# Apply stage of a quantised self attention: small products between pairs of heads split into parts, two PSUM banks with an order each, and the norm's rows and the value integers moved to GpSimd

**Profile.** How to read it: one execution, slowest core, us unless ns; L and a number is a source line. 1 busy time by engine, 2 the same in 40 slices (tenths; PEclk the granted TensorE clock), 3 DMA queues, 4 the chain that set the end, 5 groups by cost and what they waited for, 6 DMA issues and landing times. The chain is left out here.

```text
span 942.4 us, 15006 instructions; the slowest of 8 cores (919.2 to 942.4 us)
## 1 busy us (share of the span) xinstructions
PE 805.8 (86%) x5400; PEld 456.8 (48%) x5400; DVE 500.9 (53%) x978; ACT 440.5 (47%) x945; POOL 195.8 (21%) x392
## 2 busy tenths in 40 slices
PE   4998889999887799988688777989988899689875
PEld 3555432333323344444444434666756566457653
DVE  3667475888606776786577734125334413441621
ACT  0221246888846666773056673104725310580450
POOL 1003264566204000100366520010010001001000
PEclk9999955999957789999789996999999999688997
DMA  8300000000000000000500000220024223200000
GB/s 235 72 1 1 0 1 2 1 2 2 2 1 1 1 1 1 1 2 0 211 35 1 2 1 16 95 74 16 1 74 172 78 71 93 64 1 1 1 1 14
DMA packets 10135, 31.76 MB, mean 34 GB/s; under 512 B 2768, under 2 KB 6384, under 8 KB 9296
## 3 DMA queue, kind: packets, MB, share of 16 engines
q1 hardware_dynamic: 9776, 29.34, 9.6%
q10 hardware_dynamic: 288, 1.48, 0.6%
HBM read 30.48 MB, written 0.33 MB: 33 GB/s over the span
## 5 line engine op out<-in xcount | busy, mean ns | idle before, releaser
L1685 DVE TENSOR_REDUCE max_all<-units 128x4 f32<-128x1024 f32 (+1 forms) x120 | 143.5, 1200 | 40.7 <-PE units L1527 20.2
L1657 ACT ACTIVATE l0s_statistics_E<-units,scalars 128x512 f32<-128x512 f32 x160 | 105.4, 688 | 33.9 <-PE units L1552 32.8
L1972 ACT ACTIVATE l0s_apply_E<-units,scalars 128x1024 f32<-128x1024 f32 x80 | 87.4, 1117 | 30.0 <-PE units L1866 30.0
L1552 PE MATMUL units<-l0s_statistics_shifted,arena 32*128 32x256 bf16 x320 | 66.8, 307 | 10.0 <-ACT l0s_statistics_E L1657 9.9
L2054 DVE TENSOR_SCALAR l0s_apply_E_int<-l0s_apply_E 128x1024 bf16<-128x1024 f32 x80 | 54.9, 687 | 30.5 <-ACT l0s_apply_E L1972 30.4
L1657 ACT ACTIVATE l0c_statistics_E<-units,scalars 120x512 f32<-120x512 f32 x80 | 50.7, 684 | 24.8 <-PE units L1549 24.8
L1565 PE MATMUL units<-l0s_statistics_E,l0s_statistics_ones 128*32 128x256 f32 x640 | 61.5, 464 | 0.8 <-ACT l0s_statistics_E L1657 0.8
L1177 PE MATMUL units<-l0s_wqkv_sb,project_turned 128*128 128x320 f32 x192 | 58.9, 451 | 1.5 <-DVE project_turned L1024 1.5
L167 PE MATMUL units<-ident_sb 128*128 128x128 f32 x212 | 31.4, 310 | 19.9 <-DMA ident_sb<-in_ident 11.2
L1177 PEld LDWEIGHTS units<-l0s_wqkv_sb,project_turned 128*128 128x128 f32 x192 | 35.5, 195 | 20.8 <-issue 9.7
L1894 PE MATMUL units<-l0s_apply_E_int,l0s_apply_V 128*32 128x256 bf16 x320 | 34.8, 302 | 12.5 <-DVE l0s_apply_E_int L2054 8.9
(11 more groups left out here) (383 smaller groups left out, 1593.2 us busy)
## 6 DMA issues: line engine op xcount, KB each, us to landing
arena<-in_l0f_w SPq DMA_DIRECT2D x1, 3840.0 KB, 13.2
weights<-in_l1f_w SPq DMA_DIRECT2D x1, 3840.0 KB, 13.2
x_sb<-in_x SPq DMA_DIRECT2D x1, 1920.0 KB, 18.3
arena<-in_l0f_w SPq DMA_DIRECT2D x1, 1600.0 KB, 16.3
weights<-in_l1f_w SPq DMA_DIRECT2D x1, 1600.0 KB, 16.3
arena<-in_l_wo SPq DMA_DIRECT2D x1, 1600.0 KB, 7.4
l0s_wqkv_sb<-in_l0s_wqkv ACTq DMA_DIRECT2D x1, 1440.0 KB, 9.7
weights<-in_l1s_wo SPq DMA_DIRECT2D x1, 800.0 KB, 5.2
```

What stands on the lines that cost most here:

```text
L1552: return nc.tensor.matmul(exp_bank(i * U + u)[0:key_parts, n * N:(n + 1) * N], k_of(i, j, r, k * 128, k * 128 + key_parts), shifted[r:r + ...
L1657: nc.scalar.activation(E[0:key_parts, m % E_UNITS, 0:cols], exp_bank(m)[0:key_parts, 0:cols], ACT.Exp, scale=S[0:key_parts, SCORE:SCORE + ...
L1685: nc.vector.tensor_reduce(G.max_all[:, i * HALVES:(i + 1) * HALVES, AT_ONCE * p:AT_ONCE * (p + 1)] .rearrange("p t h -> p h t"), scores_of ...
L1972: nc.scalar.activation(E[0:kk, n % BUFFERS], unit(n)[0:kk, :, 0:KT * N], ACT.Exp, scale=S[0:kk, SCORE:SCORE + 1]).then_inc(exp_ready.sem, 1)
```

**Starting point.**

| what | value |
|---|---|
| time, median of 3 runs | 934.76 us (929.62 to 937.26) |
| the profiled execution's own time | 944.23 us |
| its span on the slowest core (core 5) | 942.4 us; the cores span 919.2 to 942.4 us |
| TensorE busy in the span | 805.8 us (86%) |
| VectorE, ScalarE, GpSimd busy | 500.9, 440.5, 195.8 us |
| apply phase of `l0s` in the trace | from 285.25 us to 452.1 us |

**Computes.**

```python
B, N, C, H, M, CC = (8, 256, 320, 20, 77, 192)
def fq_sym(x, bits=8):
    qmax = 2.0 ** (bits - 1) - 1.0
    delta = jnp.maximum(jnp.max(jnp.abs(x)), 1e-08) / qmax
    q = jnp.clip(jnp.round(x / delta), -qmax - 1.0, qmax) * delta
...
def attention(x, ctx, Wq, Wk, Wv, Wo, bo, heads):
    q = fq_sym(x @ Wq)
    k = fq_sym(ctx @ Wk)
    v = fq_sym(ctx @ Wv)
...
    scores = jnp.einsum('bhnd,bhmd->bhnm', q, k) * dh ** (-0.5)
    w = jax.nn.softmax(scores, axis=-1)
    w = fq_zero(w)
    out = jnp.einsum('bhnm,bhmd->bhnd', w, v)
...
    return out @ Wo + bo
h = attention(layer_norm(x, ln1_g, ln1_b), layer_norm(x, ln1_g, ln1_b), Wq1, Wk1, Wv1, Wo1, bo1, heads)
x = x + h
h = attention(layer_norm(x, ln2_g, ln2_b), ctx, Wq2, Wk2, Wv2, Wo2, bo2, heads)
```

**Change tried.**

- `out` and `Q`, each 3 products over parts of the channels, are no longer made as blocks of 3 after one pair: each product (a piece) is put after a pair of its own. A piece of `out` waits only for its own part of the copied outputs.
- Each of the two banks has an order of its own: the first rows' products use one, the second rows' the other.
- The queries are turned in two pieces (4 tiles and 1) instead of three, as transposes that write bf16 to PSUM, and ScalarE copies 1024 columns and 256.
- `xT` lies two batches behind the scores instead of one, and `Q` three instead of two. The loop after the last pair has 3 rounds instead of 2. The turned rows and the outputs have two buffers each; the turned rows lie in the store of weights that are no longer used.
- The rows of the layer norm and the value integers (from the second batch on) are computed by GpSimd instead of VectorE.
- VectorE's other work is placed anew: at step 0 of a batch the maximum of the projected queries, the first two turned parts, one addition of rows and the norm's statistics; at step 5 an addition; at step 6 the last turned part.

```diff
@@ -976,34 +980,34 @@
...
-    def __getitem__(self, m):
-        return self.tiles[m % 2]
-
-    def wait_free(self, pe, m):
-        if m >= 2:
-            pe.wait_ge(self.empty[m % 2], m // 2)
-
-    def wait_filled(self, eng, m):
-        eng.wait_ge(self.fill[m % 2], m // 2 + 1)
-
-    def wait_read(self, eng, m):
-        eng.wait_ge(self.empty[m % 2], m // 2 + 1)
-
-    def filled(self, m):
-        return self.fill[m % 2], 1
-
-    def read(self, m):
-        return self.empty[m % 2], 1
+    def __getitem__(self, use):
+        return self.tiles[use[0]]
+
+    def wait_free(self, pe, use):
+        if use[1]:
+            pe.wait_ge(self.empty[use[0]], use[1])
...
-        oT = P.sb("oT", [128, 3, N])
+        oT = P.sb("oT", [128, 2 if own_kv else 1, 3, N])
...
-        CHUNKS = [(0, 1), (2, 3), (4,)]
-        USES = {1: [("q", 1)], 2: [("out", 0)], 3: [("q", 2)], 4: [("out", 1)], 5: [("Q", 0)], 6: [("q", 0)],
-                7: [("Q", 1)], 8: [("xT", 0), ("xT", 1)]}
+        CHUNKS = [(0, 1, 2, 3), (4,)]
+        THIRDS = (0, 1, 2)
+        PIECES = {1: [("q", 1, 0), ("Q", 1, 2)], 2: [("out", 0, 0), ("Q", 1, 0)], 3: [("out", 0, 1), ("Q", 1, 1)],
+                  4: [("out", 0, 2)], 5: [("xT", 1, 0)], 6: [("q", 0, 0), ("Q", 0, 0)],
+                  7: [("out", 1, 0), ("Q", 0, 1)], 8: [("out", 1, 1), ("Q", 0, 2)], 9: [("out", 1, 2), ("xT", 0, 0)]}
         if not own_kv:
-            USES = {1: USES[1], 2: USES[2], 3: USES[3], 4: USES[4]}
-        LAG = {("q", 0): -1, ("q", 1): 0, ("q", 2): 0, ("Q", 0): 2, ("Q", 1): 2}
+            PIECES = {1: [("q", 1, 0)], 2: [("out", 0, k) for k in THIRDS], 4: [("out", 1, k) for k in THIRDS]}
+        ORDER_OF = {"q": lambda c: (0,), "xT": lambda c: (0,), "out": lambda c: THIRDS,
+                    "Q": lambda c: ((0, 1, 2), (2, 0, 1))[c]}
+        BANK_OF = {("q", 0): 1, ("q", 1): 0}
+        LAG = {("q", 0): -1, ("q", 1): 0, ("xT", 0): 2, ("xT", 1): 2, ("Q", 0): 3, ("Q", 1): 3}
+        DRAIN = 3 if own_kv else 1
         batch_of = lambda i, kind, c: i - LAG.get((kind, c), 1)
...
+                    if 0 <= batch < batches and k == ORDER_OF[kind](c)[0]:
+                        bank = BANK_OF.get((kind, c), c)
+                        use[batch, kind, c] = bank, used[bank]
+                        used[bank] += 1
...
-            norm = TurnedNorm(P, G.qw["l0c_gb"], 1)
+            free = G.qw["l0s_wqkv"][:, :, :].rearrange("p k c -> p (k c)")[:, 0:2 * 3 * N]
+            norm = TurnedNorm(P, G.qw["l0c_gb"], 2, store=free.rearrange("p (a k n) -> p a k n", a=2, n=N))
...
+        def value_integers(ops, i, s):
+            kp = key_tiles[0]
+            out = V[0:kp, i % 2, :, :].rearrange("p t (m s a r) -> p (t m) s a r", s=2, a=2, r=SLOT)
+            src = v_scaled[0:kp, :].rearrange("p (m s a d) -> p m s a d", s=2, a=2, d=DH)
+            return ops.tensor_scalar(out[:, :, s, :, s * DH:(s + 1) * DH], src[:, :, s], MAGIC, None, ALU.subtract)
...
+                def values(i):
+                    scaled_values(i)
+                    if i >= 2:
+                        g.wait_ge(*pv_done.at(i - 2, PAIRS))
+                    g.wait_ge(*v_scaled_ready.at(i, 1))
+                    for s in range(2):
+                        last = value_integers(nc.gpsimd, i, s)
+                    last.then_inc(v_ready.sem, 1)
+
+                def normalise(i):
+                    norm.gpsimd(g, i)
+                    if i >= 1:
+                        banks.wait_filled(g, use[i - 1, "xT", 0])
+                        banks.wait_filled(g, use[i - 1, "xT", 1])
+                    norm.rows_normalised(g, nc.gpsimd, i)
+
+                scaled_values(0)
...
-                for i in range(batches):
-                    if i + 1 < batches:
-                        values(i + 1)
-                    if own_kv:
-                        norm.gpsimd(g, i)
+                if own_kv:
+                    for i in range(batches + 2):
+                        if i >= 2:
+                            normalise(i - 2)
+                        if i + 1 < batches:
+                            values(i + 1)
...
-                def bank_use(i, kind, c):
+                def piece(i, kind, c, k):
                     if (i, kind, c) not in use:
                         return
-                    m = use[i, kind, c]
-                    banks.wait_free(pe, m)
+                    at, order = use[i, kind, c], ORDER_OF[kind](c)
+                    if k == order[0]:
+                        banks.wait_free(pe, at)
                     if kind == "q":
                         if (i, c) == (1, 0):
                             pe.wait_ge(rest_shifts_ready, 1)
                         for n, j in enumerate(CHUNKS[c]):
                             for t in range(HALVES):
-                                last = nc.tensor.matmul(banks[m][:, n * N + t * 128:n * N + (t + 1) * 128],
-                                                        int_rows(G, i, t)[:, j * 128:(j + 1) * 128],
-                                                        G.ident_bf16[:, :], start=True, stop=True)
+                                last = nc.tensor.transpose(
+                                    banks[at].bitcast(BF16)[:, n * N + t * 128:n * N + (t + 1) * 128],
+                                    int_rows(G, i, t)[:, j * 128:(j + 1) * 128], G.ident_bf16[:, :])
                     elif kind == "out":
-                        pe.wait_ge(*o_copied.at(i, O_TILES))
-                        for k in range(O_TILES):
-                            last = nc.tensor.matmul(banks[m][:, 0:C], oT[:, k, c * 128:(c + 1) * 128], wo[:, k, :],
-                                                    start=k == 0, stop=k == O_TILES - 1)
+                        pe.wait_ge(*o_copied.at(i, k + 1))
+                        last = nc.tensor.matmul(banks[at][:, 0:C], oT[:, i % 2, k, c * 128:(c + 1) * 128], wo[:, k, :],
+                                                start=k == order[0], stop=k == order[-1])
                     elif kind == "xT":
-                        last = norm.transpose(pe, i, ((0, 1), (2,))[c], banks[m])
+                        last = norm.transpose(pe, i, ((0, 1), (2,))[c], banks[at])
                     else:
-                        for half in range(2):
-
-                            banks.wait_read(pe, use[i, "xT", half])
-                        for k, ck in enumerate(CKS):
-                            last = nc.tensor.matmul(banks[m][:, 0:C], norm.channels(i, k, c),
-                                                    G.qw["l0c_wq"][0:ck, k, :], start=k == 0, stop=k == 2)
-                    last.then_inc(*banks.filled(m))
+                        banks.wait_read(pe, use[i, "xT", k // 2])
+                        ck = CKS[k]
+                        last = nc.tensor.matmul(banks[at][:, 0:C], norm.channels(i, k, c),
+                                                G.qw["l0c_wq"][0:ck, k, :], start=k == order[0], stop=k == order[-1])
+                    if k == order[-1]:
+                        last.then_inc(*banks.filled(at))
...
-                    banks.wait_read(pe, use[i, "q", p // 4])
+                    banks.wait_read(pe, use[i, "q", p // 8])
...
-                    for kind, c in USES.get(p, []):
-                        bank_use(batch_of(i, kind, c), kind, c)
+                    for kind, c, k in PIECES.get(p, []):
+                        piece(batch_of(i, kind, c), kind, c, k)
                 for n in (batches * PAIRS - 2, batches * PAIRS - 1):
                     weights_times_v(n)
-                for i in (batches, batches + 1):
-                    for p in sorted(USES):
-                        for kind, c in USES[p]:
-                            bank_use(batch_of(i, kind, c), kind, c)
+                for i in range(batches, batches + DRAIN):
+                    for p in sorted(PIECES):
+                        for kind, c, k in PIECES[p]:
+                            piece(batch_of(i, kind, c), kind, c, k)
...
-                     banks[m][:, 0:len(js) * N]).then_inc(*banks.read(m))
+                     banks[m].bitcast(BF16)[:, 0:len(js) * N]).then_inc(*banks.read(m))
...
+                def copies_out(i, p):
+                    for c in range(2):
+                        if filled_in.get(("q", c)) == p and (batch_of(i, "q", c), "q", c) in use:
+                            queries_out(batch_of(i, "q", c), c)
+                        if filled_in.get(("Q", c)) == p and (batch_of(i, "Q", c), "Q", c) in use:
+                            projected_out(batch_of(i, "Q", c), c)
...
-                def values(i):
-                    v.wait_ge(*v_scaled_ready.at(i, 1))
-                    kp = key_tiles[0]
-
+                def first_values():
+                    v.wait_ge(*v_scaled_ready.at(0, 1))
                     for s in range(2):
-                        out = V[0:kp, i % 2, :, :].rearrange("p t (m s a r) -> p (t m) s a r", s=2, a=2, r=SLOT)
```

(130 more changed lines are left out.)

6 lines of the change are left out of this document (3 added, 3 removed).

**Estimate beforehand.** TensorE was taken to bound. Late rounding (5 to 6 us), about cancelled by a Q block of 4 us leaving the loop, a longer end (6) and start (0.5) summed to 7 to 8 us slower: 941 us, range 928 to 952.

**Outcome.** The edit cost 7.0% of the run time.

| | before | after |
|---|---|---|
| time, median of 4 runs each | 934.75 us (929.62 to 937.26) | 1001.51 us (998.64 to 1003.72) |
| ratio | | 1.0697, 95% interval 1.0654 to 1.0741 |
| spans of the cores | 919.2 to 942.4 us | 992.9 to 999.0 us |

The change made the kernel 67 us slower, 7%. The forecast was 941 us with a range to 952, so the direction was right and the size was far off. Some executions of a kernel run on one die, or both, at a lower clock and take longer; the ratios leave these out, the medians do not.

A forecast was written before the change was run, and what follows sets the result against it.

The forecast's parts named there:

- VectorE's lump of work at step 0: In VectorE's step 0: maximum, two turned parts, an addition and statistics, about 3.9 us during which no exponential is rounded.
- one wait of TensorE at step 3: In each batch, TensorE reaches the next pair's integers 2 to 3 us too early and waits for late rounding.
- The forecast of 18.5 us a batch: In the loop's last four or five batches: 1.2 us more than now each, or 5 to 6 us.
- No product is removed: In the loop's steady batches, only waiting, some 1.2 us a batch, can be won by spreading the pieces.
- The forecast's gain from spreading them: In the loop: spreading the pieces wins at most some 1.2 us of waiting a batch, about 7 us over six batches.
- The end of the stage: Behind the loop: three Q blocks instead of two and the last batch's chain of work, estimated 6 us more.
- Moving work to GpSimd: Value integers and norm rows leave VectorE, which does not bound; GpSimd and VectorE may slow each other a little.
- The set-up: At the start: zeroing a doubled buffer and a first query copy of 1024 columns add about 0.5 us.
- The forecast's way to the other side: In the loop: lump hidden, 16.2 us a batch; loop wins 7 us, Q block 4, end gives back 5: about 929 us.

**Why the prediction was wrong.**

**The main cause, which the prediction left out: TensorE stood twice a batch for a PSUM bank that VectorE emptied late, and its clock fell behind each wait.** After the change the loop of the stage took 185.3 us where it had taken 140.9 (core 3), and TensorE waited 26.9 us in it, ten times up to 2.9 us, to turn queries into a PSUM bank from which VectorE had yet to read the turned rows of another batch. The runs show it: with the first bank's reads moved ahead of VectorE's rounding and the queries put before the turned rows in the second bank, the time fell from 1001.5 to 967.5 us, half of the loss; with the norm's rows and the value integers on VectorE too it was 961.3 us, and with a third late read, of the output products at step 5, moved ahead as well the loop was back at 144.6 us (144.2 to 147.8 over the cores) and the kernel 1.9% above before. Moving one read alone, the one of step 6, won only 3 us (998.3): the wait at step 1 stayed.

**Where the reasoning failed first: the banks were not followed.** The forecast added up how busy each engine is, and asked where VectorE's lump of work at step 0 meets the rounding. It priced a batch of ten steps, one for each pair of heads, at 18.5 us, with one wait of TensorE at step 3, and treated the two banks as free whenever a piece wanted them. Each bank passes from piece to piece in a fixed order, and every hand-over goes through the queue of the engine that reads it. At step 6 the queries wanted the bank filled at step 5, and between stood, in VectorE's order, a rounding, a copy, an addition and another rounding: 2.8 us. The diff had all of this: PIECES puts `xT` of the second bank at step 5 and `q` at step 6, and the vector loop reads it at the end of step 6.

**The price of the clock was left out.** The forecast took every duration at full clock. In the loop the granted clock fell from 0.88 to 0.71, between the levels of 2.4 and 1.2 GHz, and TensorE was busy 25.2 us longer on no more products, beside 19.2 us more of idle time. Four score products took 0.39 us ahead of a wait and 0.61 us behind it. With 18 products a batch whose results are not used put into the waits, the clock was 0.91 and the kernel 23 us faster (978.9 us). In a steady batch TensorE was busy 21.5 us at a clock of 0.75, and 16.8 us at full clock in the kernel with three late reads put right: of the 10.0 us that a batch lost, the clock has 4.7, about as much as the idle time, 4.5. The Trainium skill (TensorE: Matmul & The Clock Gate, Part 1) says that the clock's default is the throttled one and that activity releases the throttle; these runs agree: 0.71 with the waits idle, 0.91 with products in them.

**VectorE's lump of work at step 0 was sized rightly and given the wrong role.** The forecast put the maximum, turned parts, an addition and the norm's statistics there, 3.9 us without a rounding, and 3.9 us were measured. It was to stop TensorE at step 3, for 2 to 3 us. But the bank had stopped it at step 1 already, 2.9 us before the queries, and the waits for late integers in the whole loop came to 3.3 us, less than the 7.0 before the change. The forecast of 18.5 us a batch met 27.3. With the three late reads put right a batch took 19.0 us at full clock, near the forecast's number but not by its mechanism: late rounding was 0.7 us of it, where it had been 0.3, and no such wait in the steady batches was longer than 0.6 us.

**The pieces were priced at nothing.** "No product is removed" was right, but in the kernel with the three late reads put right a steady batch keeps TensorE busy 16.8 us where it was 16.0, both at full clock. That the split and the new order cost these 0.8 us is the nearest reading; no run put the products back together. The forecast's gain from spreading them, up to 1.2 us a batch, did not come in either: idle time was 2.2 us a batch for 1.3. Its terms also add up to 7 to 8 us, which is 942 to 943 us and not the 941 named.

**The end of the stage was seen and mis-sized.** 6 us more were forecast, 17.0 measured: from the last exponential to the last maximum it took 18.8 us before and 35.8 after (core 3). Three things add up. The projections of the last batches wait for banks and norm rows. They run at a clock of 0.77 for 0.91. And GpSimd's norm rows take 2.85 us for a batch where VectorE's took 0.8; with them and the value integers back on VectorE the end was 6 us shorter. From the timeline of after:

```profile
475.59 1.43 PE L1886 MATMUL units<-l0c_wq_sb,l0s_wqkv_sb 64*128 64x320 f32 x2 [2.66 <-DVEq L2043]
...
491.34 2.85 POOL L279 TENSOR_SCALAR l0s_apply_xn<-x_sb,l0s_apply_mv,l0s_apply_rstd 128x320 f32<-128x320 f32 x2 [0.20 <-POOL l0s_apply_rstd L291]
...
492.92 0.27 PE L1021 MATMUL units<-ident_sb,l0s_apply_xn 128*64 128x128 f32 x1 [1.98 <-POOL l0s_apply_xn L279]
...
506.43 0.82 DVE L2059 TENSOR_REDUCE l0s_apply_maxima<-arena 128x1 f32<-128x640 f32 x1 [6.31 <-ACT arena L1987]
```

The remaining 11 us of the end belong to the longer lag by this reading; no run took the lag back, so that part is argued and not shown.

**Moving work to GpSimd neither helped nor hurt in the loop**, as forecast: with it back on VectorE and all else as changed the kernel took 1000.9 us. With the waits for the banks undone it cost 6 us (967.5 for 961.3), half of them at the end of the stage. The set-up cost 0.9 us for the forecast 0.5.

**The forecast's way to the other side** (the buffers hide the lump, 16.2 us a batch, 929 us) did not come in. Even with the banks put right, 1.4 to 1.9% above before was the best that was measured; most of that is the end of the stage, still 28 to 32 us where it was 18 to 20.

**What to carry to other kernels.**

Before costing a new order of work by busy time, write down for each shared bank or buffer who fills it, who reads it, and what stands ahead of that read in the reader's queue. A read that frees a bank for the engine that bounds belongs ahead of that step's long work, and all such reads have to be moved: one alone won almost nothing here. And count a wait of TensorE at more than its length: here 4.5 us more of idle time in a batch came with 4.7 us of lower clock. Work given a longer lag comes back at the end of the stage, with nothing left to cover it; here that is argued from the traces and not shown by a run.

**What the runs showed of the hardware.**

TensorE's clock fell on waits of under 3 us: from 340 to 460 us stretches of 20 us of the changed kernel, with such waits in them, ran at 0.73 to 0.79, where before the change they ran at 0.91 to 1.00 up to 440 us. Shorter waits can do it too: with the two late reads of the turned rows put right, four score products took 0.39 us up to a wait of 1.5 us that ended at 351.5 us, and 0.61 us at 355.3 (core 3). In the first 40 us of the loop the clock was low before the change as well (0.60 and 0.67).

Products whose results are not used kept the clock up and paid for themselves: 30.2 us of them in the loop made the kernel 23 us faster.

GpSimd took 1434 ns (median) for the 128x320 rows of the norm that VectorE did in 444, before and after:

```profile
L275 DVE TENSOR_SCALAR l0s_apply_xn<-x_sb,l0s_apply_mv,l0s_apply_rstd x16: 427/444/930, 325.4 to 444.9; 128x320 f32<-128x320 f32 x16
```

```profile
L279 POOL TENSOR_SCALAR l0s_apply_xn<-x_sb,l0s_apply_mv,l0s_apply_rstd x16: 1422/1434/1504, 323.7 to 492.8; 128x320 f32<-128x320 f32 x16
```

The Trainium skill (GPSIMD Engine Reference, 4.1 Engine selection) puts GpSimd at about half of VectorE's speed for two inputs and roughly at line rate for one. Here, with one tensor and two per-row operands, it was 3.2 times slower, and the measurement decides. The value integers (128x320, bf16 out) took 1374 ns for 314.
